# Expert weights split by halves and quarters and requested earlier, two table first uses, and fills in TensorE's first pauses

## The chip, the core and the metric

The kernel runs on one core of a Trainium2 chip. Five engines work from their own in-order queues and meet only at semaphores: TensorE (PE; its weight loads are PEld), VectorE (DVE), ScalarE (ACT), GpSimd (POOL) and SyncE (SP), which issues most of the transfers. The metric is the device time of one execution in microseconds (us), the median of several runs.

## What is computed

A transformer layer on x of shape 8 x 512 x 256: causal attention with 16 heads of 64, then a mixture of 8 experts in which each token uses the best two.

```python
x = x + attention(layernorm(x), W_K, W_Q, W_V, W_O)
xt = layernorm(x).reshape(-1, 256)
gates = softmax(xt @ gate_w)
topk_g, topk_i = top_k(gates, 2)
tok_w = topk_g.sum(-1)
h = gelu(einsum('nd,edh->enh', xt, w1) + b1)      # 8 experts, hidden 128
y = einsum('enh,ehd->end', h, w2) + b2
out = einsum('end,ne,n->nd', y, sel, tok_w)
x = x + out
```

## The kernel before

Every float32 operand of a product that needs full accuracy is held as two float32r parts, "hi" (a rounding copy) and "lo" (what the copy left, by a subtraction). A product is then three matmuls: hi*hi, hi*lo, lo*hi. That is why each weight is copied (ScalarE, `weight_hi`) and subtracted (VectorE or GpSimd) before it is used, and why almost every TensorE result is followed by a ScalarE copy and a VectorE subtraction.

**Attention** runs over 8 sequences (b) and 16 heads (h), so 128 heads in all; "head 125" is b=7, h=13. Two heads are a pair and share one key and one query product (`k_or_q`); the keys of a pair are copied across partitions by two transfers (`duplicate`). In each head TensorE makes the scores (`scores`), transposes the probabilities of the head before (`transposes`) and, once a pair is done, its output z (`head_outputs`). VectorE masks and takes row maxima, ScalarE takes exponentials and copies the transposed probabilities out of PSUM (`pt_copy`), GpSimd divides by the row sums (`divide`, four instructions per head). Work of the neighbouring sequences is put into fixed heads: value products (`v0`, `v1`), output products (`o0`, `o1`), transposed normed rows for the next sequence (`xnt`) and for the router (`mxt`), and router logits.

**The experts** follow. For the first six sequences the normed rows are scattered by expert into an array in memory during attention; after it, 31 blocks of 256 rows are read back, taken through one expert each (`block_transposes`, `block_up`, `block_down` on TensorE; `hidden` with Gelu on ScalarE; `block_output` on VectorE; weights of the block's expert copied by GpSimd in `block_weights`) and stored. Then GpSimd gathers two rows per token from these results (`gather`, 48 indirect transfers) and VectorE combines them, while TensorE takes the last two sequences densely through all eight experts (`up`, `mask_unit`, `down`).

**What the change touches.** All four attention weights lie in one tile, `w_split`, as `w_part(i, part)` with i = 0 to 3 for keys, queries, values, output and part 0 for hi, 1 for lo. The expert weights reuse that room once attention no longer reads it: w1 takes the key weight's place, w2 the query's, and b2, the transposed selections `selT` and the one-hot rows `block_hot` the value's. Both expert weights arrive as raw float32 in the first half of the value tile, `w1_raw`, one after the other. SyncE asks for w1 (L355 to L358) after `duplicate(62)`, for w2 (L389 to L392) after the first four block loads and after w1's lo part is done. ScalarE makes w1's hi part in head 124, w2's in head 127, each as one copy of 2,048 columns (L641 to L645); VectorE makes w1's lo part in head 125 (L1131), GpSimd w2's between the first two `block_weights` and the first `hidden_lo` (L534). GpSimd clears the room for b2 in head 126 (L504), after which b2 is loaded. The exponentials of the last sequence's gates are a power of e on GpSimd (L544), placed before the gathers. At the start TensorE runs five matmuls on constants (L1362) while the first rows arrive. The first use of Gelu, which makes ScalarE load another function table, is `hidden(0)`.

The order on every engine is the order in which the code is written; nothing is scheduled by a planner.

## Time and profile before

| | us |
|---|---|
| runs before | 1075.78, 1074.21, 1071.92 |
| median | 1074.21 |
| the profiled execution | 1077.59 |
| its span, first to last instruction | 1075.9 |
| TensorE matmul busy in it | 1016.4 (94%) |
| ScalarE busy | 777.8 (72%) |
| VectorE busy | 715.7 (67%) |
| GpSimd busy | 450.5 (42%) |
| mean granted TensorE clock | 0.979 of full |

The profile comes from one execution. Its page gives busy times, the chain of work that ended last, and groups of instructions with their mean lengths and what ended the idle time before them. The trace behind it can be asked for a stretch in order of time (the timeline), for the granted clock in a stretch (the windows), for one line's transfers and how long they took to land, and for who waited for whom. A span on TensorE is modelled at its end, so a start is firmer than a length. A float32 matmul of 512 columns on constants appears as two records.

### The profile page before, as it was taken

How to read it: one execution, taken by the hardware profiler on the slowest of the kernel's cores; microseconds unless marked ns; L12 is line 12 of the kernel's file. 1: busy time of each engine (PE TensorE's matmuls, PEld its weight loads, DVE VectorE, ACT ScalarE, POOL GpSimd, SP SyncE). 2: the span in 40 equal slices, each digit the busy share in tenths (PEclk: the TensorE clock that was granted, in tenths of full speed). 3: DMA queues.
4: the chain of work that ended last, by engine and by line, in shares of the span. 5: the costliest groups of instructions: out<-in, count | busy, mean ns of one | idle time of the engine just before them, and what ended most of it. 6: DMA issues, size and time to landing. Idle time of an engine off the chain costs nothing.

```text
span 1075.9 us, 19763 instructions
## 1 busy us (share of the span) xinstructions
PE 1016.4 (94%) x6404; PEld 809.5 (75%) x6404; DVE 715.7 (67%) x2212; ACT 777.8 (72%) x1984; POOL 450.5 (42%) x747
## 2 busy tenths in 40 slices
PE   6999999999999999999999999999999998999882
PEld 4777777777777777778787777777777676899772
DVE  4666656767666667776766676667667685566565
ACT  4887878787787777786977687868686866576331
POOL 3333333332633363326433442245333533566775
PEclk8999999999999999999999999999999997999997
DMA  6511111111211121112111211112111255376355
GB/s 215 157 40 41 40 41 40 40 40 40 79 41 40 40 74 46 30 36 64 51 40 40 69 50 40 41 55 64 39 41 36 64 168 157 104 220 214 103 173 152
DMA packets 41941, 82.36 MB, mean 77 GB/s; under 512 B 5680, under 2 KB 21872, under 8 KB 41840
## 3 DMA queue, kind: packets, MB, share of 16 engines
q1 hardware_dynamic: 37232, 68.51, 22.5%
q0 software_dynamic: 4608, 12.59, 3.7%
q8 instruction: 53, 0.87, 0.3%
q14 instruction: 48, 0.39, 0.1%
HBM read 24.95 MB, written 22.54 MB: 44 GB/s over the span
## 4 chain that ended last, share of the span: by engine, by line
PE 74%; DVE 9%; POOL 7%; ACT 4%; issue 3%; DMA 2%; POOLq 0%; DVEq 0%; SPq 0%; ACTq 0%
PE kq_bank L1249 16%; PE aux_bank L1249 16%; PE z_bank L1334 12%; PE sc_bank L1302 12%; PE pt_bank L1316 11%; POOL v_sb L554 4%; DVE s_sb L852 3%; ACT pt_sb L620 2%; DVE q_stk L841 2%; PE pt_bank L1451 2%; POOL s_sb L469 2%; PE aux_bank L1345 1%; PE sc_bank L1429 1%; PE aux_bank L1278 1%; ACT s_sb L608 1%
## 5 line engine op out<-in xcount | busy, mean ns | idle before, releaser
L469 POOL TENSOR_SCALAR s_sb<-s_sb,row_inv 128x512 f32<-128x512 f32 x504 | 263.2, 539 | 525.7 <-DVE row_inv L861 524.5
L608 ACT ACTIVATE s_sb<-s_sb,neg_max 128x512 f32<-128x512 f32 (+3 forms) x512 | 282.0, 554 | 17.2 <-DVE neg_max L852 11.5
L852 DVE CUSTOM_DVE_ANT_0 s_sb<-sc_bank,mask 128x512 f32<-128x512 f32 (+3 forms) x512 | 220.4, 487 | 87.2 <-PE sc_bank L1302 86.7
L620 ACT ACTIVATE pt_sb<-pt_bank 128x512 f32<-128x512 f32 (+1 forms) x384 | 198.5, 517 | 58.2 <-PE pt_bank L1316 56.8
L1249 PE MATMUL kq_bank<-xnT,w_split 128*128 128x512 f32 x786 | 212.5, 406 | 5.4 <-DVE xnT L824 2.3
L1316 PE MATMUL pt_bank<-ident,s_sb 128*128 128x128 f32 x1280 | 189.4, 279 | 19.7 <-ACT pt_sb L620 12.9
L1302 PEld LDWEIGHTS sc_bank<-k_dup,q_stk 128*128 128x128 f32 x1024 | 173.6, 191 | 26.2 <-issue 4.8
L1302 PE MATMUL sc_bank<-k_dup,q_stk 128*128 128x512 f32 (+3 forms) x1024 | 179.5, 318 | 3.3 <-DMA k_dup<-k_dup 2.8
L1249 PEld LDWEIGHTS kq_bank<-xnT,w_split 128*128 128x128 f32 x786 | 139.7, 190 | 54.6 <-issue 14.0
L1316 PEld LDWEIGHTS pt_bank<-ident,s_sb 128*128 128x128 f32 x1280 | 140.3, 141 | 40.3 <-issue 24.5
L1334 PE MATMUL z_bank<-pt_sb,v_sb 128*64 128x512 f32 (+3 forms) x1024 | 168.1, 450 | 0.4 <-issue 0.4
L601 ACT ACTIVATE q_stk<-kq_bank 64x512 fp32r<-64x512 f32 x126 | 74.6, 592 | 73.6 <-PE kq_bank L1249 72.9
L861 DVE RECIPROCAL row_inv<-row_sum 128x2 f32<-128x2 f32 x256 | 41.7, 165 | 104.8 <-ACT s_sb L608 100.9
L1334 PEld LDWEIGHTS z_bank<-pt_sb,v_sb 128*64 128x64 f32 x1024 | 62.5, 137 | 55.9 <-issue 45.6
L1249 PE MATMUL aux_bank<-w_split,xnT 128*128 128x512 f32 x372 | 103.3, 413 | 0.0
L1249 PEld LDWEIGHTS aux_bank<-w_split,zT 128*128 128x128 f32 x744 | 90.9, 191 | 12.2 <-issue 12.2
L608 ACT ACTIVATION_READ_ACCUMULATOR s_sb<-s_sb,neg_max 128x1 f32 x512 | 97.9, 191 | 0.0
L1249 PE MATMUL aux_bank<-w_split,zT 128*128 128x256 f32 x744 | 96.8, 286 | 0.0
L831 DVE TENSOR_TENSOR k_dup<-kq_bank,k_dup 64x512 fp32r<-64x512 f32 x128 | 87.8, 686 | 2.6 <-ACT k_dup L594 1.7
L841 DVE TENSOR_TENSOR q_stk<-kq_bank,q_stk 64x512 fp32r<-64x512 f32 x126 | 86.8, 689 | 2.9
L594 ACT ACTIVATE k_dup<-kq_bank 64x512 fp32r<-64x512 f32 x128 | 75.8, 592 | 13.8 <-PE kq_bank L1249 12.7
L1249 PEld LDWEIGHTS aux_bank<-w_split,xnT 128*128 128x128 f32 x372 | 66.0, 190 | 22.1 <-issue 5.8
(196 smaller groups left out, 1090.2 us busy)
## 6 DMA issues: line engine op xcount, KB each, us to landing
k_dup<-k_dup SPq DMA_DIRECT2D x128, 256.0 KB, 3.5
xnT<-grouped_x SPq DMA_DIRECT2D x31, 256.0 KB, 3.0
grouped_y<-pt_sb SPq DMA_DIRECT2D x31, 256.0 KB, 2.8
x_sb<-x SPq DMA_DIRECT2D x8, 512.0 KB, 7.1
y<-x_sb SPq DMA_DIRECT2D x7, 512.0 KB, 3.5
v_sb<-w SPq DMA_DIRECT2D x8, 256.0 KB, 4.4
grouped_x<-mask SPq DMA_DIRECT2D x8, 256.0 KB, 2.4
grouped_x<-mask SPq DMA_DIRECT2D x1, 1792.0 KB, 8.1
```

Source lines behind the costliest of these rows:

```text
L469: last = pool.tensor_scalar(s, s, row_inv[:, head % 2, t:t + 1], 1.0, ALU.mult, ALU.mult)
L594: last = act.activation(k_dup[r, pair % 2, head, 0, :], kq_bank[r, :], ACT.Copy)
L601: last = act.activation(q_stk[r, pair % 2, head, :], q_bank[pair][r, :], ACT.Copy)
L608: act.activation(s, s, ACT.Exp, bias=neg_max[:, head % 2, t:t + 1], scale=-1.0, accum_out=row_sum[:, head % 2, t:t + 1]).then_inc(exp_done, 1)
L620: act.activation(pt_sb[:, pair % 2, head % 2, at:at + width], pt_bank[n % 2][:, 0:width], ACT.Copy)\
L831: last = dve.tensor_tensor(k_dup[r, pair % 2, head, 1, :], kq_bank[r, :], k_dup[r, pair % 2, head, 0, :].bitcast(F32), ALU.subtract)
L841: last = dve.tensor_tensor(q_stk[o, pair % 2, head, :], q_bank[pair][r, :], q_stk[r, pair % 2, head, :].bitcast(F32), ALU.subtract)
L852: dve.tensor_tensor_reduce(out=s_sb[:, head % 2, S_AT[t]:S_AT[t] + n], in0=sc_bank[unit][:, at:at + n], in1=mask[:, SEQ - n:SEQ], scale=-S ...
L1249: last = pe.matmul(out_ap, s, v, start=(n == 0), stop=(n == len(terms) - 1))
L1302: last = pe.matmul(sc_bank[unit][:, at:at + n], q_stk[:, pair % 2, head % 2, t * P:(t + 1) * P], k_dup[:, pair % 2, head % 2, part, 0:n], ...
L1316: last = pe.transpose(pt_bank[n % 2][:, at:at + P], s_sb[:, head % 2, col:col + P], ident[:, :])
L1334: last = pe.matmul(z_bank[64 * head:64 * head + 64, j * P:SEQ], v_sb[:, j, f:f + DH], pt_sb[:, pair % 2, head, PT_AT[j]:PT_AT[j] + n], sta ...
```

## The change

SyncE asks for w1 one pair earlier, ahead of `duplicate(62)`, and for w2 quarter by quarter behind `duplicate(63)` and ahead of the block loads, each quarter after GpSimd has made w1's lo part of the same quarter. The hi parts are made by ScalarE in halves, w1 at the ends of heads 122 and 123, w2 at the ends of 125 and 126; the lo parts by GpSimd in quarters, w1 in heads 123 and 124, w2 in 125 and 126. w1 moves to the value weight's room, b2 and `selT` to the key weight's, `block_hot` to the tile `earlier`. ScalarE uses Gelu on one column ahead of the last z copy. The last gate exponentials move from GpSimd's power to ScalarE, again followed by a use of Gelu on one column. TensorE gets two matmuls on constants behind the first transposes and three behind the second key product, and its wait for all block outputs ahead of the dense stage is spread over the first selection matmul (30 of 31) and the second up product (all).

```diff
@@
-        w1s = [w_part(0, r).rearrange("p (e c h) -> p e c h", e=NE, c=NC) for r in range(2)]
+        w1s = [w_part(2, r).rearrange("p (e c h) -> p e c h", e=NE, c=NC) for r in range(2)]
...
-        tables = w_part(2, 1)
-        block_hot = tables[:, 0:NBLK]
+        block_hot = earlier[:, 0:NBLK]
...
+        W1_HI_IN, W2_HI_IN = {10: 0, 11: 1}, {13: 0, 14: 1}
+        W1_LO_IN, W2_LO_IN = {11: (0, 1), 12: (2, 3)}, {13: (0, 1), 14: (2, 3)}
@@ sync
-            for pair in range(2, NPAIR * NB - 1):
+            for pair in range(2, NPAIR * NB - 2):
                 duplicate(pair)
             sp.wait_ge(z_ready, NPAIR * (NB - 1) + HALF)
             for a in range(NT):
                 sp.dma_start(w1_raw[:, a, :].rearrange("p (e c h) -> p e c h", e=2, c=NC),
                              w1[2 * a:2 * a + 2].rearrange("e (c p) h -> p e c h", p=P)).then_inc(d_w1, 16)
+            duplicate(NPAIR * NB - 2)
@@
             duplicate(NPAIR * NB - 1)
+            for a in range(NT):
+                sp.wait_ge(w1_lo, a + 1)
+                sp.dma_start(w2_raw[:, a, :].rearrange("p (e d) -> p e d", e=2),
+                             w2[2 * a:2 * a + 2].rearrange("e p d -> p e d")).then_inc(d_w2, 16)
@@
-            sp.wait_ge(w1_lo, 1)
-            for a in range(NT):
-                sp.dma_start(w1_raw[:, a, :].rearrange("p (e d) -> p e d", e=2),
-                             w2[2 * a:2 * a + 2].rearrange("e p d -> p e d")).then_inc(d_w2, 16)
@@ gpsimd
+            def w1_low(parts):
+                for a in parts:
+                    pool.wait_ge(moe_w_hi, a // 2 + 1)
+                    pool.tensor_tensor(w_quarter(2, 1, a), w1_raw[:, a, :],
+                                       w_quarter(2, 0, a).bitcast(F32), ALU.subtract).then_inc(w1_lo, 1)
...
+                    if b == NB - 1 and h in W1_LO_IN:
+                        w1_low(W1_LO_IN[h])
+                    if b == NB - 1 and h in W2_LO_IN:
+                        w2_low(W2_LO_IN[h])
@@
-            expert_weight_lo(3, w1_raw, *(w_part(1, r).rearrange("p (a n) -> p a n", a=NT) for r in range(2)), w2_lo)
@@
-            pool.wait_ge(route_step, routed(NS + 1, HEAD))
-            pool.tensor_tensor(gate[:, :, :].rearrange("p t e -> p (t e)"), euler[:, 0:1].broadcast_to([P, NT * NE]),
-                               logit[:, :, :].rearrange("p t e -> p (t e)"), ALU.pow).then_inc(route_exp, 1)
@@ scalar
+                if b == NB - 1 and h in W1_HI_IN:
+                    half = W1_HI_IN[h]
+                    weight_hi(w1_raw[:, 2 * half:2 * half + 2, :], w_half(2, half), d_w1, 16 * NT, moe_w_hi)
+                if b == NB - 1 and h in W2_HI_IN:
+                    half = W2_HI_IN[h]
+                    weight_hi(w2_raw[:, 2 * half:2 * half + 2, :], w_half(1, half), d_w2, 16 * NT, moe_w_hi)
                 if b == NB - 1 and h == 15:
                     weight_hi(b2_raw, b2s[0], d_b2, 16 * NT, moe_w_hi)
-                    weight_hi(w1_raw, w_part(1, 0).rearrange("p (a n) -> p a n", a=NT), d_w2, 16 * NT, moe_w_hi)
                 if b == NB - 1 and h == 12:
-                    weight_hi(w1_raw, w_part(0, 0).rearrange("p (a n) -> p a n", a=NT), d_w1, 16 * NT, moe_w_hi)
@@
+            def use_gelu():
+                act.activation(var_eps[:, 0:1], b1_sb[:, 0:1], ACT.Gelu)
...
             xg_hi(1)
+            use_gelu()
             z_part(last_pair)
@@
+            gate_exp(NB - 1)
+            use_gelu()
@@ vector
-                    if b == NB - 1 and h == 13:
-                        weight_lo(w1_raw, w_part(0, 0).rearrange("p (a n) -> p a n", a=NT),
-                                  w_part(0, 1).rearrange("p (a n) -> p a n", a=NT), moe_w_hi, 1, w1_lo)
@@ tensor
+            def keep_busy(count):
+                for _ in range(count):
+                    pe.matmul(sc_bank[0][:, :], ident[:, :], mask[:, :], start=True, stop=True)
...
             for u in range(NC):
                 xnt_unit(u, start_bank[u])
+            keep_busy(2)
...
             k_or_q(1, wk, 0)
+            keep_busy(3)
@@
-            pe.wait_ge(w2_lo, 1)
+            pe.wait_ge(w2_lo, 4)
@@ up(n), mask_unit(n)
+                if n == 1:
+                    pe.wait_ge(yg_ready, NBLK)
...
+                if n == 0:
+                    pe.wait_ge(yg_ready, NBLK - 1)
...
-            pe.wait_ge(yg_ready, NBLK)
```

On ScalarE, from the last exponential of head 124 on, before: `pt_sb<-pt_bank` is a probability copy, `w_split<-v_sb` a weight's hi part, `w_split<-mask` the clearing of `selT`, `q_stk` the query of pair 63, `xnT` the transposed rows for the router.

```order
L608 ACTIVATE s_sb,row_sum<-s_sb,neg_max 128x128
L620 ACTIVATE pt_sb<-pt_bank 128x256
L568 ACTIVATE w_split<-v_sb 128x2048
L647 ACTIVATE w_split<-mask 128x512 x2
L601 ACTIVATE q_stk<-kq_bank 64x512 x2
L576 ACTIVATE xnT<-aux_bank 128x512
```

The same place now, and the end of head 125:

```order
L629 ACTIVATE s_sb,row_sum<-s_sb,neg_max 128x128
L641 ACTIVATE pt_sb<-pt_bank 128x256
L672 ACTIVATE w_split<-mask 128x512 x2
L622 ACTIVATE q_stk<-kq_bank 64x512 x2
L597 ACTIVATE xnT<-aux_bank 128x512
...
L641 ACTIVATE pt_sb<-pt_bank 128x256
L589 ACTIVATE w_split<-v_sb 128x1024
L597 ACTIVATE xnT<-aux_bank 128x512
L648 ACTIVATE zT<-z_bank 128x512
```

The long copy ahead of the query copy is gone, and half a copy of w2, with a wait for w2's load, stands ahead of the second `xnT` copy and z.

On GpSimd, the end of the last heads before, from the last division of head 126: the clearing for b2, the four divisions of head 127, b2's lo part, and further on w2's.

```order
L469 TENSOR_SCALAR s_sb<-s_sb,row_inv 128x128
L506 MEMSET xn 128x256
L469 TENSOR_SCALAR s_sb<-s_sb,row_inv 128x512
L469 TENSOR_SCALAR s_sb<-s_sb,row_inv 128x384
L469 TENSOR_SCALAR s_sb<-s_sb,row_inv 128x256
L469 TENSOR_SCALAR s_sb<-s_sb,row_inv 128x128
L510 TENSOR_TENSOR w_split<-xn,w_split 128x256
```

The same place now:

```order
L479 TENSOR_SCALAR s_sb<-s_sb,row_inv 128x128
L507 TENSOR_TENSOR w_split<-v_sb,w_split 128x512 x2
L534 MEMSET xn 128x256
L479 TENSOR_SCALAR s_sb<-s_sb,row_inv 128x512
L479 TENSOR_SCALAR s_sb<-s_sb,row_inv 128x384
L479 TENSOR_SCALAR s_sb<-s_sb,row_inv 128x256
L479 TENSOR_SCALAR s_sb<-s_sb,row_inv 128x128
L555 TENSOR_TENSOR w_split<-xn,w_split 128x256
```

Two quarters of w2 stand ahead of the clearing and of the divisions of head 127.

On SyncE, from the key copies of pair 63 on, before:

```order
L337 DMA k_dup<-k_dup 64x1024 x2
L373 TENSOR_LOAD tab_int
L373 ISA x2
L375 ISA
L375 DMA xnT<-grouped_x 128x512
```

and now:

```order
L346 DMA k_dup<-k_dup 64x1024 x2
L382 DMA v_sb<-w 128x2x256 x4
L387 TENSOR_LOAD tab_int
L387 ISA x2
L389 ISA
L389 DMA xnT<-grouped_x 128x512
```

The four requests for w2 stand ahead of the first block load; before, they stood behind the fourth.

## Rows read from the trace of the kernel before

**Rows 1.** The page's chain that ended last: share of the span by engine

```profile
PE 74%; DVE 9%; POOL 7%; ACT 4%; issue 3%; DMA 2%; POOLq 0%; DVEq 0%; SPq 0%; ACTq 0%
```

**Rows 2.** Timeline, start: start us, us, engine line op, out<-in, [idle before, releaser]

```profile
7.79 0.19 PEld L1363 LDWEIGHTS sc_bank<-mask,ident 128*128 128x128 f32 x1 [0.24 <-issue]
...
13.51 2.93 PE L1249 MATMUL kq_bank<-xnT,w_split 128*128 128x512 f32 x6 [2.30 <-DVE xnT L824]
...
13.72 2.29 DVE L770 TENSOR_TENSOR w_split<-pt_sb,w_split 128x2048 fp32r<-128x2048 f32 x1 [0.27 <-ACT w_split L568]
...
19.12 1.19 SPq L337 DMA_DIRECT2D k_dup<-k_dup  x2
...
23.76 2.58 PE L1302 MATMUL sc_bank<-k_dup,q_stk 128*128 128x512 f32 x8 [2.79 <-DMA k_dup<-k_dup]
...
30.67 1.55 PE L1249 MATMUL aux_bank<-w_split,xnT 128*128 128x512 f32 x6
...
34.11 1.91 ACT L568 ACTIVATE w_split<-pt_sb 128x2048 fp32r<-128x2048 f32 x1
...
34.77 1.37 PE L1302 MATMUL sc_bank<-k_dup,q_stk 128*128 128x512 f32 x8
```

**Rows 3.** Windows: stretch, us, busy PE, PEld, DVE, ACT, POOL, PEclk, DMA, GB/s

```profile
12.00:13.00 1.00, 0.00 (x0) 0.00 (x0) 1.00 (x3) 1.00 (x1) 0.00 (x0) 0.89 1.05 354
```

**Rows 4.** Page's group of divisions, then timeline of heads 124 to 127

```profile
L469 POOL TENSOR_SCALAR s_sb<-s_sb,row_inv 128x512 f32<-128x512 f32 x504 | 263.2, 539 | 525.7 <-DVE row_inv L861 524.5
...
889.52 1.91 ACT L568 ACTIVATE w_split<-v_sb 128x2048 fp32r<-128x2048 f32 x1
...
896.60 4.08 POOL L469 TENSOR_SCALAR s_sb<-s_sb,row_inv 128x512 f32<-128x512 f32 x4 [5.42 <-DVE row_inv L861]
...
896.82 2.58 PE L1302 MATMUL sc_bank<-k_dup,q_stk 128*128 128x512 f32 x8 [0.47 <-DVE q_stk L841]
...
897.41 2.58 DVE L770 TENSOR_TENSOR w_split<-v_sb,w_split 128x2048 fp32r<-128x2048 f32 x1
...
902.36 3.56 PE L1345 MATMUL aux_bank<-gates_w,xnT 128*128 128x16 f32 x16
...
908.30 2.47 PE L1302 MATMUL sc_bank<-k_dup,q_stk 128*128 128x512 f32 x8
```

**Rows 5.** Timeline: requests, b2 on ScalarE; landing of w2's four loads (L391)

```profile
892.55 1.14 SPq L337 DMA_DIRECT2D k_dup<-k_dup  x2
...
908.68 1.36 SPq L395 DMA_DIRECT2D xn<-b  x4
...
914.09 0.41 ACT L568 ACTIVATE w_split<-xn 128x256 fp32r<-128x256 f32 x1
...
DMA to landing us min/median/max: 3.3/3.8/5.6
```

**Rows 6.** Timeline, end of attention: GpSimd, ScalarE, TensorE

```profile
917.09 4.53 POOL L510 TENSOR_TENSOR w_split<-v_sb,w_split 128x2048 fp32r<-128x2048 f32 x1
...
922.34 1.28 ACT L706 ACT_TABLE_LOAD   x1
...
923.63 0.47 ACT L706 ACTIVATE pt_sb<-kq_bank,b_now 128x256 f32<-128x256 f32 x1
...
926.45 3.04 PE L1249 MATMUL z_bank<-w_split,zT 128*128 128x256 f32 x24
```

**Rows 7.** Timeline, seam and end; landing of the last block stores (L381)

```profile
997.84 5.41 POOL L545 TENSOR_TENSOR gate<-euler,logit 128x32 f32<-128x32 f32 x1
...
999.19 0.69 DVE L1149 COPY pt_sb<-pt_bank 128x512 f32<-128x512 f32 x1 [0.91 <-PE pt_bank L1451]
...
1003.43 1.11 POOL L554 DMA_INDIRECT v_sb<-grouped_y,index  x1 [0.17 <-issue]
...
DMA to landing us min/median/max: 2.0/2.0/4.2
...
1059.35 1.23 DVE L1185 TENSOR_TENSOR v_sb<-v_sb 128x1024 f32<-128x1024 f32 x1 [2.54 <-DMA v_sb<-grouped_y,index]
```

29 lines of the change are left out of this document (17 added, 12 removed).

## The prediction, made before the changed kernel was run

> **What bounds the kernel now.** I read the chain of waits first: it says which engine's work the end hangs on [rows 1]. TensorE holds 74% of it, so over most of the span a gap on TensorE is time. Then I read the timeline at the three places the diff touches: the first 36 us, the last four heads (heads 124 to 127, from about 884 to 918), and the seam between the grouped blocks and the gathers (from about 996 on). The reader is to see three things.
>
> At the start, TensorE waits 2.30 us for the transposed rows, and its first product of six matmuls takes 2.93 us where a later one takes 1.55 [rows 2]. The windows say why: the granted clock averages 0.89 in the stretch from 12 to 13, so it falls there from full (2.4 GHz) to half (1.2 GHz), inside that wait [rows 3]. Behind the next long wait, for the first k_dup copy, the eight score matmuls take 2.58 us, where those of the next head take 1.37 [rows 2].
>
> In the last heads the chain leaves TensorE. GpSimd's division of head 125 takes 4.08 us, where four of the mean length of 539 ns are 2.2, beside VectorE's subtraction of 2,048 columns of w1 (2.58 us), and ScalarE has a 1.91 us copy of the same weights in its queue [rows 4]. TensorE runs these heads at half clock: eight score matmuls take 2.58 and 2.47 us, the logits 3.56.
>
> At the seam GpSimd spends 5.41 us on a power of 32 columns and only then starts its 48 gathers. These run one behind the other to the end, so the dense stage beside them is not what ends the kernel: VectorE waits 2.54 us for gathered rows before its last combine [rows 7].
>
> **The start.** The fills: two matmuls behind the first transposes, three behind the second key product. One fill is two records, and at full clock a record begins every 0.19+0.24 = 0.43 us (weight load and the gap before it), so a fill is 0.86 us [rows 2]. Two of them cover 11.2 to 12.9 of a gap that ends at 13.51, so they delay nothing and leave 0.6 us idle. If the clock holds, the first key product takes 1.55 instead of 2.93 us and ends at about 15.1. The query product cannot start before VectorE has the low half of its weight at 13.72+2.29 = 16.01, where it starts now; it gains its own 1.2 us. ScalarE is busy with the third weight until 15.5, so the key copy starts 1.0 us sooner, and with it the k_dup request now at 19.12. The scores, now at 23.76, start at 22.7. Three fills after the second key product (about 18.1 to 19.7) end at 22.3, under the transfer. Then the eight scores take 1.37 instead of 2.58 us, and the first two value products 1.5 each instead of 2.9 and 2.0. What is late next is ScalarE: it evicts the first value bank behind the exponentials of head 0, at 26.4, so the third value product starts at about 27.1. Four products later ScalarE's copy of the output weight, now at 34.11, starts at 30.8. **I take 3.3 us**; everything after it hangs on this chain. Ends: 3.8 us if the eviction comes sooner; if the clock falls anyway, two fills last 3.4 us and end 1.1 after the need, and three last 5.1 and put the scores 3.4 us later than now: -3.4.
>
> **The last heads.** Requests: w1 is now asked for ahead of the copy of pair 62, when the first half of the value tile is read (about 865). Four issues end at about 869 and the pair's keys are ready at 873.5, so nothing is queued behind them. The zero rows then start some 3.9 us sooner, and the copy of pair 63, now at 892.55 behind them, goes out when its keys are ready, at 888.8 [rows 5]. ScalarE's copies of w1 by halves, 1.0 us each, fall into its waits at the ends of heads 122 and 123 (2.0 and 1.6 us): free. GpSimd's subtractions, 4.53/4 = 1.13 us a quarter [rows 6], fall into its waits of 3.8 to 6 us between divisions: free, and VectorE's 2.58 us are gone.
>
> So in head 124 ScalarE loses 1.91 us in front of the query copy of pair 63, which now follows its product at once: 1.8 us sooner. The scores of head 126, last held by that query (idle ahead of 896.82, released by VectorE), start at about 895.0. The division of head 125 starts 1.8 us sooner and takes 2.1 us: it ends at 896.9, not 900.68 [rows 4].
>
> A new wait stands behind it. At the end of head 125 ScalarE waits for all four quarters of w2. The last is asked for when GpSimd has the low part of w1's fourth quarter, at about 893.5, and this load landed after 3.3 to 5.6 us, 3.8 in the median [rows 5]: 897 to 899. ScalarE gets there at 895.8. Queued behind are the second transposed half for the logits, z, and the probability copies; VectorE and then TensorE wait for them. I take 897.5, the copy to 898.5, VectorE's low half to 899.5: the logits start then instead of 902.36, 2.9 us sooner. From here the clock decides: at full clock the logits, last transposes, head output and scores save 4.0 us in all up to head 127, at half clock nothing. TensorE is idle for about 1.9 of the 3 us ahead of the logits, much as at 894 to 896.8, where the clock fell. The scores of head 127, now at 908.30, start at 905.2 or 902.6.
>
> Then the bias b2. Its space is cleared on GpSimd behind the last w2 quarters, at about 907.2 in both cases, and the load now asked for at 908.68 lands, by an estimate from the smallest landing shown (2.0 us) and the four issues, at 910.7. ScalarE, which takes it at 914.09 now, waits for it or just meets it, at about 910.7 to 911. Behind it the 1.9 us copy of w2 is gone. Against the probability copy of head 127 (now 916.7) that is 911.8, 4.9 us sooner, when the clock held; when it did not, the division of head 127 comes last and it is 3.8. **I take 4.3 us.** Ends: 6.5 if both loads land at once, 0 if w2 lands after the 8.1 us of the zero rows, at 901.6, with the clock at half.
>
> **Cheap parts.** The Gelu table load ahead of z takes 1.28 us off ScalarE, but TensorE then has two output units in front of the first down product, of which the second takes 3.04 us from 926.45 on, and the first hidden block is ready by 925.4 [rows 6]; the same cover hid the 4.53 us of w2's low part. Nothing, either way. The moved tables (w1 to wv's place, the one-hot rows into `earlier`) change addresses only: nothing.
>
> **The seam.** The gathers need the last stored block. Its copy ends at 999.19+0.69 = 999.88, and stores there land after 2.0 us: 1001.9. GpSimd, free of the power, starts at 1002.0 instead of 1003.43: **1.4 us**, with 0 (a landing of 4.2 us) and 1.6 as ends. ScalarE gets instead a table load, the exponential, a second load and a first use, 1.28+0.23+1.28+0.2 = 3.0 us from 997.1, until 1000.1; the first dense Gelu, with TensorE no longer waiting for the last copy, is asked for at about 1000.8. Hidden; and a miss would fall into the dense stage, which has VectorE's 2.54 us of waiting at its end.
>
> This is where the Trainium skill speaks against the change. The rows show a table load of 1.28 us with its first use 1.29 us behind its start [rows 6]. "ScalarE: Activation LUTs", section "What ACT_TABLE_LOAD costs", adds a drain of about 1.38 us to every switch, some 2.66 us in all. By an estimate from it the two loads would end 2.8 us later, at 1002.9, and the dense stage would start 2 us late; the trace does not agree for a queue that was empty, and even then the sum stays, since 2 us fit into the 2.54 us wait.
>
> **Sum.** 3.3+4.3+1.4 = 9.0 us. The profiled execution took 1077.59 us, its span 1075.9: it would take 1068.6. The median of the runs is 1074.21, 3.4 us under it, so I forecast **1065.2 us**.
>
> **Rivals.** (a) The clock does not hold at the start: the fills cost -3.4 and the rest brings 5.7, so 1071.9. For it: the clock fell once after bursts with short gaps in heads 125 and 126. Against: the idle left between 11.2 and 19.7 is 0.6, 0.9 and 0.5 us. A fall at one place only would leave about 2 us of the start's gain: 1066.5. (b) The last heads gain nothing, because the w2 wait on ScalarE takes the place of VectorE's subtraction: 1074.2-4.7 = 1069.5. For it: b2 waits too. Against: it needs a landing 4 us later than the median. (c) Only the start and the seam miss, the heads go as said: 1069.9. (d) Slower: ScalarE, in order, stands at the end of head 125 until w2 lands, and the price is one for one. The heads' gain is gone with a landing at about 901.8 and that of the whole at 906.5; from there on the kernel is slower. A landing at 910.3 would give 1078.0. Against it: that is 17 us after the request, where the longest of these loads took 5.6 [rows 5]. (e) The change is not doing what it says: the division of head 125 still takes 4 us because GpSimd's long time was not VectorE's subtraction. Then 2 us are missing: 1067.2.
>
> **Chances.** The forecast with its two clock cases and (e), 0.66; (b) 0.12; (a) 0.09; (c) 0.07; (d) 0.02; better than all ends, under 1060, 0.04. A measurement here can tell about 0.3%, 3.2 us. Faster by more is below 1071.0: the forecast and the good case, three quarters of (b) and (c), which lie only 1.1 to 1.5 us under that line, and a fifth of (a) give 0.86; within 0.3%: 0.12; slower: 0.02. The range 1061 to 1070.5 leaves out (a), half of the good case, (d) and the tail of the forecast, under 0.2 together.
>
> **What would show it.** Right: six matmuls at 13.5 in under 1.7 us; scores of head 0 before 23; the output weight's copy near 31; head 125's division near 2 us; a ScalarE wait of 1 to 3 us at the end of head 125 and one at b2; the first down product, now at 929.3, near 921.7; the first gather 1.4 us closer to it. Wrong: half clock in the windows from 13 to 19; a w2 landing after 900; a gather that still starts 3.5 us behind the last block's copy. The sum would break most easily at the clock of heads 125 to 127, where 4 us hang on about half a microsecond of gaps.

## The result and the profile after

The changed kernel takes 1066.83 us in the median (1065.77 to 1067.55 in five runs), the kernel before beside it 1074.05 (six runs, 1071.92 to 1075.78): a ratio of 0.9934, with a 95% interval of 0.9919 to 0.9949. That is 7.2 us less. One further execution of the changed kernel took 3404 us and is left out. The forecast was 1065.2, with 1061 to 1070.5 as its range.

The profiled executions lie further apart than the medians: 1077.59 us before, 1066.16 now (span 1064.2, clock 0.992), 11.4 us. The one before was 3.5 us over the median of its kernel, the one after 0.7 under it, and 3.5 + 0.7 is the whole difference from 7.2. What follows reads the profiled executions; the experiments then say how much of it a median keeps.

The chain of the page, which answers to [rows 1]. TensorE holds 3 points less of it.

```profile
PE 71%; DVE 10%; POOL 7%; ACT 5%; issue 3%; DMA 2%; SPq 0%; POOLq 0%; DVEq 0%; ACTq 0%
```

**The start**, as the timeline of TensorE and then of ScalarE has it (against [rows 2]):

```profile
10.91 1.88 PE L1390 MATMUL sc_bank<-mask,ident 128*128 128x512 f32 x4
13.38 1.65 PE L1276 MATMUL kq_bank<-xnT,w_split 128*128 128x512 f32 x6 [0.59 <-DVE xnT L856]
...
22.53 1.46 PE L1329 MATMUL sc_bank<-k_dup,q_stk 128*128 128x512 f32 x8 [0.40 <-DMA k_dup<-k_dup]
...
30.67 1.91 ACT L589 ACTIVATE w_split<-pt_sb 128x2048 fp32r<-128x2048 f32 x1
```

The two fills (four records) end inside the wait, the first key product takes 1.65 us instead of 2.93, the first scores 1.46 instead of 2.58, and the output weight's copy comes at 30.67, 3.44 us sooner. The window shows full clock where [rows 3] had 0.89 (the columns are the same):

```profile
12.00:13.00 1.00, 0.79 (x2) 0.00 (x0) 1.00 (x3) 1.00 (x1) 0.00 (x0) 1.00 1.07 354
```

**The last heads**, from head 123 on. First GpSimd and VectorE (the timeline), each instruction by itself; the last row has all four scalings in one:

```profile
879.31 1.29 POOL L500 TENSOR_TENSOR w_split<-v_sb,w_split 128x512 fp32r<-128x512 f32 x1
879.47 1.18 DVE L1096 CAST index<-xn 128x48 uint32<-128x48 f32 x1
880.56 1.30 POOL L500 TENSOR_TENSOR w_split<-v_sb,w_split 128x512 fp32r<-128x512 f32 x1
880.68 1.32 DVE L849 TENSOR_SCALAR xn<-x_sb,mv_moe,rstd_moe 128x256 f32<-128x256 f32 x1
...
880.68 2.29 DVE L849 TENSOR_SCALAR xn<-x_sb,mv_moe,rstd_moe 128x256 f32<-128x256 f32 x4
```

In the kernel before the same cast took 0.19 us and the four row scalings 1.39:

```profile
882.97 0.19 DVE L1066 CAST index<-xn 128x48 uint32<-128x48 f32 x1
883.19 1.39 DVE L817 TENSOR_SCALAR xn<-x_sb,mv_moe,rstd_moe 128x256 f32<-128x256 f32 x4
```

Each time VectorE's instruction starts 0.1 to 0.2 us behind one of GpSimd's quarter subtractions and ends 0.05 to 0.14 us after it: 879.47 + 1.18 = 880.65 against 879.31 + 1.29 = 880.60, and 882.00 against 881.86. VectorE loses 0.99 + 0.90 = 1.9 us here, and the timeline of TensorE shows who pays; this answers to [rows 4]:

```profile
887.30 1.65 PE L1276 MATMUL kq_bank<-xnT,w_split 128*128 128x512 f32 x6 [1.18 <-DVE k_dup L863]
...
893.36 1.49 PE L1329 MATMUL sc_bank<-k_dup,q_stk 128*128 128x512 f32 x8
...
897.22 1.95 PE L1372 MATMUL aux_bank<-gates_w,xnT 128*128 128x16 f32 x16 [0.42 <-DVE xnT L856]
...
901.03 2.44 PE L1329 MATMUL sc_bank<-k_dup,q_stk 128*128 128x512 f32 x8
...
909.58 2.40 PE L1361 MATMUL z_bank<-pt_sb,v_sb 128*64 128x512 f32 x16
...
919.63 0.28 PE L1480 MATMUL pt_bank<-w_split,earlier 128*128 128x256 f32 x1
```

The same rows before, from the scores of head 123 on (its scores are at 872.56 now):

```profile
876.06 1.37 PE L1302 MATMUL sc_bank<-k_dup,q_stk 128*128 128x512 f32 x8
...
917.94 3.73 PE L1334 MATMUL z_bank<-pt_sb,v_sb 128*64 128x512 f32 x16
...
929.33 0.28 PE L1448 MATMUL pt_bank<-w_split 128*128 128x256 f32 x1
```

The scores of head 126 start at 893.36 instead of 896.82: 3.46 us sooner, which is the start's gain and nothing more. From there the lead grows. The logits are 5.14 us ahead (902.36 before), the scores of head 127 7.27 (908.30), z of the last heads 8.36 (909.58 and 917.94), the first down product 9.70. GpSimd and ScalarE behind it:

```profile
893.60 2.05 POOL L479 TENSOR_SCALAR s_sb<-s_sb,row_inv 128x512 f32<-128x512 f32 x4 [1.51 <-DVE row_inv L893]
894.90 1.06 ACT L589 ACTIVATE w_split<-v_sb 128x1024 fp32r<-128x1024 f32 x1 [0.69 <-DMA v_sb<-w]
...
907.76 0.42 ACT L589 ACTIVATE w_split<-xn 128x256 fp32r<-128x256 f32 x1 [0.86 <-DMA xn<-b]
```

The division of head 125 takes 2.05 us instead of 4.08. Both new waits that were foretold are there, for w2 (0.69 us) and for b2 (0.86 us), and both are short. The requests for w2 and their landings, answering to [rows 5]; b2 is asked for at 905.26:

```profile
888.46 4.03 SPq L382 DMA_DIRECT2D v_sb<-w  x4
...
DMA to landing us min/median/max: 2.8/3.5/4.0
```

TensorE's clock in these heads, by windows: full up to 899.7, then half until 903.

```profile
899.00:900.00 1.00, 1.00 (x6) 0.43 (x7) 0.69 (x6) 1.00 (x5) 0.00 (x0) 0.86 0.09 35
900.00:903.00 3.00, 3.00 (x10) 1.79 (x7) 1.04 (x5) 2.39 (x7) 2.62 (x5) 0.50 0.00 0
```

**The end of attention** ([rows 6]). The table load now stands ahead of the last z copy:

```profile
910.91 1.28 ACT L739 ACT_TABLE_LOAD   x1
912.20 0.20 ACT L739 ACTIVATE var_eps<-b_sb 128x1 f32<-128x1 f32 x1
```

**The seam** ([rows 7]), from the timelines of VectorE, ScalarE and GpSimd, and the last combine:

```profile
986.97 1.28 ACT L653 ACT_TABLE_LOAD   x1
988.26 0.23 ACT L653 ACTIVATE gate<-logit 128x32 f32<-128x32 f32 x1
988.51 1.28 ACT L739 ACT_TABLE_LOAD   x1
989.06 0.69 DVE L1176 COPY pt_sb<-pt_bank 128x512 f32<-128x512 f32 x1 [0.93 <-PE pt_bank L1483]
989.80 0.20 ACT L739 ACTIVATE var_eps<-b_sb 128x1 f32<-128x1 f32 x1
990.45 0.69 ACT L790 ACTIVATE s_sb<-kq_bank,b_sb 128x512 f32<-128x512 f32 x1 [0.44 <-PE kq_bank L1276]
992.71 1.52 POOL L575 DMA_INDIRECT v_sb<-grouped_y,index  x1 [4.95 <-DMA grouped_y<-pt_sb]
...
1047.66 1.23 DVE L1212 TENSOR_TENSOR v_sb<-v_sb 128x1024 f32<-128x1024 f32 x1 [2.00 <-DMA v_sb<-grouped_y,index]
```

The first gather starts 3.65 us behind the last block's copy instead of 4.24: 0.6 us. It waited for the stores. It also takes longer, 1.52 us instead of 1.11, and of that more below. The dense stage still waits for gathered rows at its end.

The spans differ by 11.7 us. Of these 3.4 lie at the start, 6.3 between there and the first down product, 0.4 in the blocks, 0.6 at the seam. From the first gather to the last it was 63.33 us and is 62.38, 0.95 less.

### The profile page after: what moved, and what is told of

It reads as the page before. It is cut to its first block, busy times and chain, and to the rows that moved or that the text cites. A ratio compares the mean times of both kernels' runs of the same rounds, so it can differ in the third digit from the quotient of the medians.

```text
span 1064.2 us, 19796 instructions
## 1 busy us (share of the span) xinstructions
PE 1009.7 (95%) x6414; PEld 803.0 (75%) x6414; DVE 714.9 (67%) x2211; ACT 781.1 (73%) x1991; POOL 448.0 (42%) x753
## 4 chain that ended last, share of the span: by engine, by line
PE 71%; DVE 10%; POOL 7%; ACT 5%; issue 3%; DMA 2%; SPq 0%; POOLq 0%; DVEq 0%; ACTq 0%
PE kq_bank L1276 16%; PE aux_bank L1276 15%; PE z_bank L1361 11%; PE sc_bank L1329 11%; PE pt_bank L1343 10%; POOL v_sb L575 4%; DVE s_sb L884 3%; ACT pt_sb L641 2%; PE pt_bank L1483 2%; DVE q_stk L873 2%; ACT s_sb L629 2%; POOL s_sb L479 2%; PE sc_bank L1461 1%; PE aux_bank L1372 1%; PE aux_bank L1305 1%
## 5 line engine op out<-in xcount | busy, mean ns | idle before, releaser
L1329 PE MATMUL sc_bank<-k_dup,q_stk 128*128 128x512 f32 (+3 forms) x1024 | 177.2, 316 | 0.5 <-DMA k_dup<-k_dup 0.4
L1343 PEld LDWEIGHTS pt_bank<-ident,s_sb 128*128 128x128 f32 x1280 | 139.4, 141 | 37.8 <-issue 23.5
L615 ACT ACTIVATE k_dup<-kq_bank 64x512 fp32r<-64x512 f32 x128 | 75.8, 592 | 12.8 <-PE kq_bank L1276 11.7
```

Of the source, the lines that this page charges most:

```text
L615: last = act.activation(k_dup[r, pair % 2, head, 0, :], kq_bank[r, :], ACT.Copy)
L1329: last = pe.matmul(sc_bank[unit][:, at:at + n], q_stk[:, pair % 2, head % 2, t * P:(t + 1) * P], k_dup[:, pair % 2, head % 2, part, 0:n], ...
L1343: last = pe.transpose(pt_bank[n % 2][:, at:at + P], s_sb[:, head % 2, col:col + P], ident[:, :])
```

## The experiments

Each ratio is against the kernel before on the same chip, with its 95% interval, and the microseconds given with a ratio are worked out from it. It is not the quotient of the two medians: the kernel before beside the first runs had 1072.11 us, and against that the medians give 1.3 us for the start and 3.1 for the weights, where the ratios below give 2.0 and 3.9. "Scores of head 0" and the like are starts in that run's timeline.

### The three parts, each alone

The start alone (kernel before, with both fills):

```diff
...
+            keep_busy(2)
             pe.wait_ge(aux_free, NC)
...
             k_or_q(1, wk, 0)
+            keep_busy(3)
```

> The kernel before with the two fills alone (two matmuls on constants behind the first transposes, three behind the second key product). Theory 1, full clock through the start, all of it kept to the end: scores of head 0 start at about 22.6 instead of 23.76, the output weight's copy at about 30.7 instead of 34.11, and the time falls by 3.4 us. Rival: later stages take it back (a transfer or a weight that is late anyway): the start is sooner but the time falls by less than 1.5 us. Rival: without the rest of the change the clock falls at 13 or 23 all the same: up to 3.4 us slower.

0.9981 (0.9970 to 0.9992), 1070.78 us in the median: 2.0 us, and 0.9 to 3.2 by the interval. Its trace has the scores of head 0 at 22.39 and the output weight's copy at 30.55, the milestones of the changed kernel. The time is gained, but against a median of the kernel before it is 2.0 and not 3.4 us.

The weights alone (changed kernel, with neither fills nor the uses of Gelu nor the new seam):

```diff
...
+            pool.tensor_tensor(gate[:, :, :].rearrange("p t e -> p (t e)"), euler[:, 0:1].broadcast_to([P, NT * NE]),
+                               logit[:, :, :].rearrange("p t e -> p (t e)"), ALU.pow).then_inc(route_exp, 1)
...
-            use_gelu()
...
-            gate_exp(NB - 1)
-            use_gelu()
...
-            keep_busy(2)
...
-            keep_busy(3)
...
+            pe.wait_ge(yg_ready, NBLK)
```

> The kernel before with the expert weights' part alone: w1 and w2 split by halves and quarters, asked for sooner, tables moved; no fills, no Gelu first use, gate exponentials still on GpSimd, dense stage with its old wait. Theory: VectorE's subtraction and the two long ScalarE copies out of the last heads bring the first down product some 6 us forward against a kernel before that ran heads 125 to 127 at half clock; by the medians 3 to 6 us less time. Rival: the w2 wait on ScalarE and GpSimd's subtractions give it back: under 1.5 us.

0.9964 (0.9948 to 0.9980), 1069.05 us: 3.9 us, 2.1 to 5.6 by the interval. Scores of head 0 at 23.5, of head 126 at 897.32, logits at 901.47, first down product at 923.93. The slow cast and the slow scalings of VectorE are there again: 1.18 us at 883.41, 2.29 at 884.63.

The traces of all runs let the heads be taken apart from the rest. From the scores of head 123 to the first down product it took 53.27 us in the profiled kernel before (876.06 to 929.33), but 51.86, 51.86, 51.96 and 51.57 in the other four traces that have the old weights (the start alone, the seam alone, the two fills alone, the three alone). The new weights took 47.45 here, 47.07 and 47.32 in the two traces of the changed kernel, 47.15 and 47.25 with the old seam and without the first Gelu (both below). So the weights save 4.6 us, and the profiled execution of the kernel before was 1.5 us worse than its fellows there: it ran the scores of head 126 at half clock, 2.58 us, where the other four took 1.46 or 1.47.

The seam alone (kernel before, with the gate exponential on ScalarE, a use of Gelu behind it, and TensorE's wait for the block outputs spread):

```diff
...
-            pool.tensor_tensor(gate[:, :, :].rearrange("p t e -> p (t e)"), euler[:, 0:1].broadcast_to([P, NT * NE]),
-                               logit[:, :, :].rearrange("p t e -> p (t e)"), ALU.pow).then_inc(route_exp, 1)
...
+            gate_exp(NB - 1)
+            use_gelu()
...
+                if n == 1:
+                    pe.wait_ge(yg_ready, NBLK)
...
+                if n == 0:
+                    pe.wait_ge(yg_ready, NBLK - 1)
...
-            pe.wait_ge(yg_ready, NBLK)
```

> The kernel before with the seam alone: the last gate exponentials on ScalarE with a first use of Gelu behind them, the wait ahead of the dense stage spread. Forecast of record for this part: 1.4 us. By the trace of the whole change the last copy of a block's output to the first gather took 3.65 us instead of 4.24: theory 2, 0.6 us, since GpSimd now waits for the stored block; a gain over 1.2 us would say that the gathers behind also run faster.

1.0010 (0.9998 to 1.0022): no gain, and by the interval 0.2 us at most. In its trace the first gather is at 997.95, 3.65 us behind the last block's copy (994.30), so the 0.6 us is there. It doesn't last. The third gather before and after (timelines of GpSimd with the old seam in the changed kernel, whose copy is at 988.55, and of the changed kernel, copy at 989.06):

```profile
995.49 1.06 POOL L578 DMA_INDIRECT v_sb<-grouped_y,index  x1 [0.30 <-issue]
995.98 1.13 POOL L575 DMA_INDIRECT v_sb<-grouped_y,index  x1 [0.30 <-issue]
```

It starts 6.94 us behind the copy in the one and 6.92 in the other. With the new seam the first three gathers take 1.52, 1.14 and 1.13 us instead of 1.11, 0.98 and 1.06, and so it is in all fourteen traces: the first gather 4.23 or 4.24 us behind the copy in the six with the old seam and 3.65 or 3.66 in the eight with the new, the third 6.92 to 6.94 in all of them. Why the earlier gathers are slower, the runs leave open.

The run showed something else of use. Its start has the code of the kernel before, and yet the timeline of TensorE reads

```profile
13.35 1.91 PE L1252 MATMUL kq_bank<-xnT,w_split 128*128 128x512 f32 x6 [2.31 <-DVE xnT L827]
15.91 2.93 PE L1252 MATMUL pt_bank<-xnT,w_split 128*128 128x512 f32 x6 [0.65 <-DVE w_split L773]
...
22.61 1.48 PE L1305 MATMUL sc_bank<-k_dup,q_stk 128*128 128x512 f32 x8 [1.21 <-DMA k_dup<-k_dup]
```

The clock fell later (14.6 to 21.5 instead of 12.8 on, by the windows), hit two products that had slack behind them, and was full again at the first scores: 22.61 instead of 23.76, at no price. Where the clock falls at the start of the kernel before differs from one execution to the next. The profiled one had it in two expensive places.

The three gains, 2.0 + 3.9 - 1.1, make 4.8 us, the whole 7.2 (6.2 in its second measurement, below). Each has an interval of some 1 to 2 us to either side, so these sums neither show nor exclude that the parts help each other.

### The two fills at the start apart

The two in front of the key product, and in another kernel the three behind the second key product:

```diff
             for u in range(NC):
                 xnt_unit(u, start_bank[u])
+            keep_busy(2)
```

> The kernel before with two fills behind the first transposes only. Seen since: a kernel whose start was the old one (seam_only) held full clock through the first gap, ran its key product in 1.6 us, and was then only at half clock for the query product. Theory, the clock at the start of the kernel before is a matter of the execution, and the first fill makes it sure: key product 1.65 us here, the later wait for k_dup (about 1.5 to 3 us without matmuls) left to chance, time 1 to 2 us under before, about that of start_only. Rival: the three fills before the scores carry the gain: no difference to before here, and the scores of head 0 at 2.5 us.

1.0004 (0.9990 to 1.0018). The key products ran at full clock, 1.66, 1.64 and 1.65 us, and then TensorE stood for the keys' copy and the clock was at half for the scores (the timeline of TensorE):

```profile
22.60 2.58 PE L1302 MATMUL sc_bank<-k_dup,q_stk 128*128 128x512 f32 x8 [2.98 <-DMA k_dup<-k_dup]
```

```diff
             k_or_q(1, wk, 0)
+            keep_busy(3)
```

> The kernel before with the three fills behind the second key product alone. If these three carry the start's gain (both fills together 0.9981, the two in front alone 1.0004), the ratio is near 0.998, the first scores take 1.5 us instead of 2.6, and their start stays near 23.5 or moves to 22.6 by whether the clock is full from 13 to 19, which is then a matter of the execution. If the gain needs both fills, the ratio is within 0.001 of 1, and the three fills run at half clock (5 us) and put the first scores later, at 24 or after.

0.9985 (0.9973 to 0.9997), 1071.36 us: 1.6 us, where both bring 2.0 (each with an interval of more than 1 us to either side). In its trace (the timeline of TensorE) the clock held from 12 to 28 with the first wait left as long as it was:

```profile
13.18 1.66 PE L1249 MATMUL kq_bank<-xnT,w_split 128*128 128x512 f32 x6 [2.06 <-DVE xnT L824]
...
22.57 1.47 PE L1302 MATMUL sc_bank<-k_dup,q_stk 128*128 128x512 f32 x8 [0.39 <-DMA k_dup<-k_dup]
```

The three fills carry the part that a median shows. They take the place of a wait of 2.8 to 3.0 us, and in each of the three traces that have it (before, the weights alone, the two alone) the scores behind it took 2.58 us. The two in front protect against a fall that is there in some executions only.

### GpSimd's quarters beside VectorE

The first pair of w1's low quarters one head earlier, so that it doesn't stand beside VectorE's cast and scalings:

```diff
-        W1_LO_IN, W2_LO_IN = {11: (0, 1), 12: (2, 3)}, {13: (0, 1), 14: (2, 3)}
+        W1_LO_IN, W2_LO_IN = {10: (0, 1), 12: (2, 3)}, {13: (0, 1), 14: (2, 3)}
```

> The changed kernel with GpSimd's first two w1 quarters in head 122 instead of 123, nothing else. Theory: in the changed kernel these two subtractions, beside VectorE's index cast and normalisation, stretch them by 1.0 and 0.9 us (1.18 and 2.29 us instead of 0.19 and 1.39), which delays the keys of pair 63 by 1.9 us. Moved, the rows are back at 0.2 and 1.4 us, scores of head 125 start 1.5 to 1.9 us sooner, and the time falls by 1 to 2 us against the changed kernel (about 1065). Rival: the stretch comes from the zero rows' transfers of those microseconds: rows stay long, no gain. Rival: the time comes back at the w2 wait: rows short, under 0.5 us.

0.9942 (0.9924 to 0.9960). The timeline of VectorE has the old lengths back, and TensorE waits 0.36 us for the keys instead of 1.18:

```profile
879.02 0.19 DVE L1096 CAST index<-xn 128x48 uint32<-128x48 f32 x1
879.25 1.38 DVE L849 TENSOR_SCALAR xn<-x_sb,mv_moe,rstd_moe 128x256 f32<-128x256 f32 x4
...
884.94 1.66 PE L1276 MATMUL kq_bank<-xnT,w_split 128*128 128x512 f32 x6 [0.36 <-DVE k_dup L863]
```

So the stretched rows were the price of the two quarters beside VectorE. But the whole 1.9 us do not come back. The first down product stands at 917.25, 2.4 us ahead of the changed kernel's; 0.4 of that come from the start (output weight's copy at 30.24), and 1.05 from the stretch between there and the scores of head 123 (871.08 here), which the edit doesn't touch. From those scores to the first down product it took 46.17 us, 0.9 less than the changed kernel's 47.07. The scores of head 125 follow those of head 124 after 6.47 us instead of 8.05, but those of head 124 follow those of head 123 after 8.89 instead of 8.18, because the moved quarters met another instruction of VectorE (timelines of GpSimd, VectorE and TensorE):

```profile
870.86 1.29 POOL L500 TENSOR_TENSOR w_split<-v_sb,w_split 128x512 fp32r<-128x512 f32 x1
870.98 1.54 DVE L1089 TENSOR_TENSOR xn<-xn 128x336 f32<-128x336 f32 x1
...
875.47 0.41 PE L1343 MATMUL pt_bank<-ident,s_sb 128*128 128x128 f32 x2 [0.68 <-ACT pt_sb L641]
```

That product of VectorE took 0.51 us in the changed kernel (at 872.46). Here it began inside GpSimd's first quarter, which ended at 872.15, and ended at 872.52. In its median, 1066.33 us, the kernel cannot be told from the changed one. The profiled execution is the lowest of six that reach up to 1068.80.

All of w1's split in head 122, with the room of b2 cleared ahead of w2's low quarters, so that w2 might be asked for sooner:

```diff
-        W1_HI_IN, W2_HI_IN = {10: 0, 11: 1}, {13: 0, 14: 1}
-        W1_LO_IN, W2_LO_IN = {11: (0, 1), 12: (2, 3)}, {13: (0, 1), 14: (2, 3)}
+        W1_HI_IN, W2_HI_IN = {10: (0, 1)}, {13: 0, 14: 1}
+        W1_LO_IN, W2_LO_IN = {10: (0, 1, 2, 3)}, {13: (0, 1), 14: (2, 3)}
...
+                    if h == 14 and b == NB - 1:
+                        pool.wait_ge(aux_ready, aux_at["mxt", NB - 2, 1] + 1)
+                        pool.memset(b2_raw, 0.0).then_inc(zero_set, 1)
                     if b == NB - 1 and h in W1_LO_IN:
                         w1_low(W1_LO_IN[h])
...
```

> The changed kernel with both halves of w1's hi part and all four quarters of its lo part in head 122, so that w2 is asked for right behind the copy of pair 63, and with b2's room cleared ahead of w2's quarters. Theory: ScalarE's waits for w2 (0.69 us) and for b2 (0.86 us) are gone and VectorE is not slowed in head 123: first down product at 916.5 or sooner against 917.25 in low_in_122, time 1 to 2.5 us under the changed kernel, about 1064.5. Rival: four subtractions in a row (5 us) hold up the division of head 123, and the time is that of the changed kernel.

0.9935 (0.9918 to 0.9953), 1066.02 us: it cannot be told from the changed kernel either. The first down product stands at 918.30, 46.68 us behind the scores of head 123. The b2 wait is gone, the w2 wait is not (the timeline of ScalarE):

```profile
893.58 1.06 ACT L589 ACTIVATE w_split<-v_sb 128x1024 fp32r<-128x1024 f32 x1 [1.18 <-DMA v_sb<-w]
```

The requests for w2 stand behind the key copy of pair 63 on SyncE (885.46), and that waits for the pair's keys; an earlier low part of w1 can't move them ahead of it. The last one went out at 889.0 instead of 892.1, but the four loads, now asked for one behind the other, took 3.9 to 4.5 us to land instead of 2.8 to 4.0, and ScalarE came 1.8 us sooner for them. My reason for the w2 wait, the fourth quarter's subtraction, was therefore only one of its conditions, and the others bind as soon as it is met.

### One more fill, for the clock of head 127

A fill behind the scores of head 126, once on top of the last kernel, once in the changed kernel:

```diff
+                    if b == NB - 1 and h == 14:
+                        for _ in range(1):
+                            pe.matmul(kq_bank[:, :], ident[:, :], mask[:, :], start=True, stop=True)
                     if head > 0:
                         transposes(head - 1, (0, 1))
```

> The same with one matmul on constants on TensorE between the scores of head 126 and the transposes of head 125, into the key bank, which is free there. Theory: gaps ahead of the logits and the narrow logit matmuls (16 columns) let the clock fall at 898 to 900; with the first gap filled it holds, the scores of head 127 take 1.37 instead of 2.4 to 2.6 us, and the first down product comes 1 to 2 us sooner, the time 1 us less. Rival: the logits themselves make it fall: no change in the clock, no gain. Rival: ScalarE or GpSimd is the bound there: clock full, under 0.5 us.

0.9933 (0.9915 to 0.9950), 1065.80 us, the lowest median of all, but within the interval of the changed kernel. The clock stayed full through all these heads: the scores of head 127, at 899.46, took 1.50 us. The window:

```profile
898.00:900.00 2.00, 2.00 (x11) 0.97 (x11) 0.77 (x6) 2.00 (x8) 0.82 (x2) 1.00 0.00 0
```

> The changed kernel with that one fill, nothing else. Theory: the clock holds from 899 to 903, 1.0 us of score time and 0.6 us of head output are saved, of which ScalarE's wait for b2 (which comes 0.86 us late there) takes back about half: 0.5 to 1 us under the changed kernel. Rival: the clock falls as before: no change.

0.9963 (0.9949 to 0.9976), 1068.96 us: by the medians 2 us slower than the changed kernel, which was not run beside it; the intervals of the two touch, and overlap in the second measurement below. From the scores of head 123 to the first down product it took 48.51 us, 1.1 to 1.4 more than in the traces without the fill. The clock fell nonetheless, sooner than in the changed kernel, and stayed at half until 905 (the window in which it fell):

```profile
898.00:900.00 2.00, 2.00 (x14) 1.74 (x13) 1.78 (x10) 1.48 (x5) 0.66 (x1) 0.70 0.39 122
```

The logits took 2.27 us and the head output behind them 1.98. One fill of 1.07 us gives no steady clock here; the same fill goes with a full clock in one kernel and with a half one in another. Nor is it needed: in the trace of the changed kernel with the old seam (below), which has no such fill, the scores of head 127 took 1.50 us at full clock. Why, these runs leave open. That trace also says what the clock is worth there: ScalarE then waited 1.72 us for b2 instead of 0.86, and the first down product came 47.15 us behind the scores of head 123, as in the traces at half clock.

### The changed kernel again, the old seam, the first Gelu

> The changed kernel once more, as the base for the kernels beside it on one chip: a ratio of 0.9934, within 0.002. If the gain of the first trace over the medians (11.4 us in the profiled executions, 7.2 in the medians) came from one unlucky execution of the kernel before, this trace has the milestones of the first one within 0.6 us outside heads 125 to 127: scores of head 0 at 22.5, copy of the output weight at 30.7, first down product at 919.6. If the start's clock is a matter of the execution in the changed kernel too, the first key product takes near 2.9 us here.

0.9942 (0.9926 to 0.9959), 1067.16 us. Scores of head 0 at 22.50 and the output weight's copy at 30.66, as in the first trace. The scores of head 127 are at 902.22 and the first down product at 920.85, 1.2 us later than there. My limit of 0.6 us outside heads 125 to 127 did not hold: 1.0 of the 1.2 us is there at the scores of head 123 already (873.53 against 872.56). All five executions of it and all five of the first set report a clock of 0.990 to 0.993, where the 17 of the kernel before beside them report 0.983 to 0.988. The start is steady. What moves by a microsecond or more from one execution to the next is the long stretch behind it: from the output weight's copy to the scores of head 123 it was 840.8 to 842.9 us in the fourteen traces, whatever the kernel.

The changed kernel with the power of e back on GpSimd and the whole wait for block outputs at the front of the dense stage:

```diff
...
+            pool.tensor_tensor(gate[:, :, :].rearrange("p t e -> p (t e)"), euler[:, 0:1].broadcast_to([P, NT * NE]),
+                               logit[:, :, :].rearrange("p t e -> p (t e)"), ALU.pow).then_inc(route_exp, 1)
...
-            gate_exp(NB - 1)
-            use_gelu()
...
+            pe.wait_ge(yg_ready, NBLK)
```

> The changed kernel with the old seam: the power of e back on GpSimd, neither the gate exponential nor the second first use of Gelu on ScalarE, and TensorE's whole wait for the block outputs back at the front of the dense stage. By the prediction (1.4 us) the first gather starts 1.4 us later against the last block's copy than in the changed kernel and the ratio is 0.0013 above it. By the two traces (4.24 us behind the copy before, 3.65 after) it is 0.6 us, a ratio 0.0006 above. By the run of the seam alone (1.001) it may be faster than the changed kernel by 0.001. The last two cannot be told apart by the medians, the gap in the trace can.

0.9943 (0.9927 to 0.9958), the changed kernel's time. The power is back, and the first gather stands 4.23 us behind the last copy (988.55) again (the timeline of GpSimd):

```profile
987.20 5.41 POOL L569 TENSOR_TENSOR gate<-euler,logit 128x32 f32<-128x32 f32 x1
992.78 1.11 POOL L578 DMA_INDIRECT v_sb<-grouped_y,index  x1 [0.17 <-issue]
```

The first gather started 0.6 us later against the copy, and the third no later (see above): the seam brings nothing that reaches the end. The row of gathers took 61.86 us from first to last instead of 62.38, which says nothing of the seam: it was 61.8 to 63.4 us in the six traces with the old one and 62.3 to 63.6 in the eight with the new.

Without the use of Gelu ahead of the last z copy:

```diff
             pt_copy(last_head, 2)
             xg_hi(1)
-            use_gelu()
             z_part(last_pair)
```

> The changed kernel without the first use of Gelu ahead of the last z copy, so that the table is loaded by the first hidden block. My theory (the load is hidden either way, behind the output products): the first hidden block ends 1.3 us later at most, TensorE still has products in front of the first down product, whose start stays where it is, and the ratio is within 0.001 of the changed kernel's. The rival: the first down product starts up to 1.3 us later and the ratio rises by 0.0012.

0.9947 (0.9931 to 0.9963). The table load moves behind the z copy, to the first hidden block at 911.61, and the first down product comes 18.49 us behind the scores of head 127, where it is 18.60 and 18.63 in the two traces of the changed kernel. Nothing either way.

## Why the prediction was right, and where it was not

**The time.** 1066.8 against 1065.2 said, inside the range, and faster by more than 0.3%, which had 0.86. The whole lies at 7.2 us where the sum was 9.0. That the number came so near is in part luck: two of its three terms were too large for a median, and inside the third a loss and a gain that were not foreseen nearly cancel.

**The start, 3.3 us: right in its mechanism and in the trace, too large for a median.** Key product 1.65 us (said 1.55), scores at 22.53 (22.7), eviction and copy of the output weight at 30.67 (30.8), 3.44 us against 3.3. In the runs of the start alone it was 2.0 us. The sum was made on one execution that paid for the clock at 12.8 and at 23, and was then set against the median as it stood, as if each execution paid both. The seam alone shows one that paid neither. Rival (a), that the clock falls in spite of the fills, is refuted: in all nine traces that have both fills the first key product takes 1.65 or 1.66 us and the first scores 1.46 or 1.47.

**The last heads, 4.3 us: the sum came near, one step of it failed.** The prediction said that GpSimd's subtractions "fall into its waits of 3.8 to 6 us between divisions: free". They do fall there and cost GpSimd nothing, but the two in head 123 stand beside VectorE's cast and scalings, which end only when the subtractions do: 1.9 us, and "the scores of head 126 ... start at about 895.0" failed with it. Net of the start they came at 896.8, where they had been: the 1.9 us that the query copy gave, as said, were the 1.9 lost at the keys. The same contention stood in [rows 4], the other way round: I had read that GpSimd's division is 2 us longer beside VectorE's subtraction, and rival (e) even turned on it, without asking what GpSimd's new subtractions would do to VectorE. That rival is refuted; the division takes 2.05 us now.

The Trainium skill has the rule: "SBUF — State Buffer", section "Who interferes with whom", says that VectorE and GpSimd share one pair of ports as an exclusive lock, that casts and `tensor_scalar` in VectorE's two-port modes and operations with two SBUF inputs can contend for it, and that the one which comes second is blocked until the first is done. The four single rows above agree with it: both of VectorE's began behind GpSimd's and ended 0.05 and 0.14 us after them. The subtraction of head 125 in the kernel before agrees from the other side (timelines of GpSimd and VectorE):

```profile
897.41 2.58 DVE L770 TENSOR_TENSOR w_split<-v_sb,w_split 128x2048 fp32r<-128x2048 f32 x1
897.83 2.51 POOL L469 TENSOR_SCALAR s_sb<-s_sb,row_inv 128x256 f32<-128x256 f32 x1
```

One division of 256 columns began inside VectorE's subtraction and ended at 900.34, 0.35 us behind its end.

What was lost there came back behind it. The w2 wait was only 0.69 us, because ScalarE came late for it too; the copy began at 894.90, net of the start 898.3, where 897.5 had been taken, and the logits gained 1.7 us instead of 2.9. But b2 came when said (net 911.2, said 910.7 to 911) and swallowed the difference. Behind b2 the copy of 1.9 us is gone as said: the probability copy of head 127 is 8.11 us sooner, net 4.7, between the two cases of the prediction (3.8 and 4.9). The sum put nothing on what comes behind it, and there z of the last heads ran at full clock, 2.40 us in sixteen where the same sixteen took 3.73 before. In all 6.3 us in this trace against 4.3 said, 4.6 against the other four traces with the old weights, and 3.9 (2.1 to 5.6) in the runs of the weights alone. The clock of these heads, at which the sum was said to break most easily, was worth less than thought at head 127: with it full there (old seam) nothing was left of it behind b2. Rivals (b) and (d) needed a w2 landing of nearly 8 us and more; the longest in the changed kernel was 4.0. Rival (c), that the start and the seam miss and the heads go as said, holds for the seam and for a third of the start.

**The cheap parts: nothing, as said.** Without the first use of Gelu the kernel takes the same time.

**The seam, 1.4 us: mis-sized, 0.6 at the first gather and nothing from the third on.** The sum put the first gather 0.1 us behind the landing. The last store was issued at 989.8 and landed after 2.0 us, as said, at 991.8, but the gather starts at 992.71, 0.9 us behind it. The remaining 0.6 us are lost again in the first three gathers, and the old seam has the changed kernel's time. "A gather that still starts 3.5 us behind the last block's copy" was named as a sign of this step being wrong, and 3.65 is it.

The drain by which the Trainium skill spoke against the change ("ScalarE: Activation LUTs", section "What ACT_TABLE_LOAD costs") isn't to be seen: behind 910.91 + 1.28 the next instruction starts at 912.20, behind 986.97 + 1.28 at 988.26, behind 988.51 + 1.28 at 989.80. ScalarE was not idle ahead of the loads: they began 0.02 us behind the instruction before. By an estimate from that section of the Trainium skill the two drains would have put the first dense Gelu at 992.8; it started at 990.45 and waited 0.44 us for TensorE.

## What to carry to other kernels

Work that is moved into another engine's idle time is free only if what runs beside it keeps its length: look up what VectorE and GpSimd do in the same microseconds, one instruction at a time. A gain that is read off one profiled execution counts the bad luck of that execution; before clock stretches are put into a sum, ask in how many executions they are there, and set fills where a long wait is always followed by slow matmuls. Between a landing and GpSimd's instruction that waits for it lay 0.9 us here: that hand-over belongs in the sum too. And where a row of transfers follows, look at the third one, not only at the first: a sooner start was gone by then. Moving work out of one collision can put it into another, as the quarters in head 122 did.

## What the runs showed of the hardware that I had not expected

- A VectorE instruction of 0.19 us took 1.18 beside a GpSimd subtraction of 512 columns, and a scaling took 1.32 us where four together take 1.39 alone; both ended with the GpSimd instruction. Moving the quarters one head back brought the old lengths back there, and made another VectorE instruction, of 0.51 us, take 1.54.
- The same code at the start had full clock in one execution where another had half: the first scores at 22.61 and 1.48 us long, or at 23.76 and 2.58.
- GpSimd started its gather 0.9 us after the landing that it waited for. That gather took 1.52 us, where the first gather behind the power took 1.11, and by the third the 0.6 us that it was ahead were gone.
- One fill of 1.07 us behind the scores of head 126 stood in one kernel with a full clock up to 912, in another with half clock from 899 to 905 and 2 us more in the median.
